# A piece of the experts' second layer and a block of products put later in the first steps of an attention loop

## The chip, the cores and the metric

The kernel runs on all 8 cores of one Trainium2 chip. Each core works on its own quarter of one batch entry and nothing is exchanged between cores. The metric is the time on the device in microseconds (us) of the slowest core; lower is better.

## What is computed

The input is x of 2 x 2048 tokens x 128. It is normalised per token (xn), and the result is x + attention(xn) + experts(xn):

```python
q = split(xn @ q_w.T + q_b, 16) / sqrt(8)      # 16 heads of 8 numbers
k = split(xn @ k_w.T + k_b, 16);  v = split(xn @ v_w.T + v_b, 16)
ctx = softmax(q @ k.T) @ v;       attn = ctx @ out_w.T + out_b
scores = softmax(xn @ gate_w.T + gate_b)       # 8 experts, top 2
for e in range(8):
    gate  = (how often e is among the top 2) * (sum of the top 2 scores)
    inter = xn @ wi.T + bi + (xn @ lora_A[e].T) @ lora_B[e].T
    out  += gate * (relu(inter) @ wo.T + bo)
```

Since all experts share wi and wo, a token needs two hidden vectors of 512 (one for each expert chosen). Their sum goes through wo once. wo is applied in four pieces, one for each chunk of 128 of the 512 hidden numbers.

## The kernel before

**Tiling.** A core owns 512 queries and reads all 2048 keys of its batch entry. Each head is gone through in 8 steps (STEPS) of two key tiles of 128, so the loop has 16 x 8 = 128 steps (NSTEP). Engines run lists written out by hand; they meet by semaphores alone, and each engine takes its list strictly in order.

**A step t of the loop on TensorE (PE)** issues, in this order:
1. `max_scores(t + 16)`: two matmuls (L842) into one of two PSUM buffers, the scores of a unit of 128 queries x 1024 keys, only to find each query's maximum. VectorE (DVE) reduces each unit (L573), 128 in all. The matmuls of unit m wait until the reduction of unit m - 2 is done. Units 0 to 15 come in pairs ahead of the loop; a head has 8 units, and the first unit of an even head also waits for the load of two heads' keys (`kM`, L311).
2. `scores(2t)` and `scores(2t + 1)`: two matmuls (L898), each into one bank of a ring of three. A bank is free when the exponential three earlier is done. ScalarE (ACT) takes one exponential for each (L718), into 12 buffers of `probs`.
3. `second(f)` in the first steps: the piece f of the experts' second layer, four products of 128 x 128 into the bank `psO` (L874). The last piece tells ScalarE, whose `read_y` (L702) copies the sum out.
4. `products(u)`: the four matmuls (L918, eight passes) that multiply the probabilities of step u with the values and add them into the same bank `psO`. They lag two steps behind the scores (PV_LAG). Ahead of the first one, PE waits for `read_y` and clears the bank with a matmul on zeros (L912).
5. at the fourth step of each head `visit(h + 1)`: a small matmul (L858) turns the maxima of the next head into rows; ScalarE copies them (`read_rows`, L688), and GpSimd (POOL) sends them by two DMAs (L449) into the rows of `qM` that the next head's scores read.

`products` and `visit` use the same bank, hence the wait of the third block of each head for `m_rows_ready`.

**Ahead of the loop** eight groups each issue two units of maxima and then up to two entries of EXPERTS, the experts' first layer and the start of the second. `second(0)` and `second(1)` are its last two entries, in groups 7 and 8.

**On ScalarE** the list for a step is: the exponential of the first half; in step s = 3 `read_rows`; the exponential of the second half; and after step Y_STEP `read_y`. **On GpSimd** the two operations that finish the experts' output with `read_y`'s copy (L463, L465) stand ahead of `send_rows(1)`.

```python
for k in range((STEPS + LEAD) // 2):           # ahead of the loop, 8 groups
    max_scores(2 * k)
    max_scores(2 * k + 1)
    ...
    for do, which in EXPERTS[2 * k:2 * k + 2]:
        work[do](which)
```

Of the kernel before, what the change touches and what calls it, by code (L numbers as in the profile page):

```python
# [30 lines left out]
H = 16  # L31
# [37 lines left out]
VISIT = 3  # L69
FIRST_VISIT, ROWS_BEHIND = 5, 4  # L70
NEB = 3
WARM, WARM_AGAIN = 18, 3
Y_STEP = 1
TAIL = NSTEP - STEPS - LEAD + 2
A_AT = {NSTEP - 5: (0, 1), NSTEP - 2: (1, 2)}
PV_LAG = 2
# [8 lines left out]
def key_tile(s, half):  # L85

    return (2 * (s // GT) + half) * GT + s % GT
# [17 lines left out]

def due_at(t):

    return range(t - PV_LAG if t > PV_LAG + 1 else 0, t - PV_LAG + 1) if t > PV_LAG else ()


def ring_order():

    order = []
    for t in range(NSTEP):
        order += [(t, 2 * t), (t, 2 * t + 1)]
    used, bank_of, after = {b: -1 for b in range(NEB)}, {}, {}
    for k, (t, n) in enumerate(order):
        if t == TAIL:
            for b in (NEB, NEB + 1):
                used.setdefault(b, -1)  # L120
        b = min(used, key=lambda c: (used[c], c))
        bank_of[n], after[n] = b, order[used[b]][1] if used[b] >= 0 else None
        used[b] = k
    return bank_of, after


def program(nc, io):
    with ExitStack() as ctx:
# [105 lines left out]
        def share(t, q):  # L234

            return t.rearrange("p (a b c) -> p b a c", a=GT // NQ, b=NQ)[:, q]
# [6 lines left out]

        EXPERTS = [("base", 1), ("fill", "am0"), ("fill", "am1"), ("low_rank", 0), ("low_rank", 1), ("base", 2),
                   ("low_rank", 2), ("low_rank", 3), ("base", 3), ("low_rank", 4), ("low_rank", 5), ("low_rank", 6),
                   ("low_rank", 7), ("second", 0), ("second", 1)]
        bank_of, bank_after = ring_order()

        def ring(n):
# [370 lines left out]
        def _(act):  # L620
# [62 lines left out]
            def read_rows(h):  # L683

                act.wait_ge(visited, h + 1)
                if h >= 2:
                    act.wait_ge(rows_loaded[h % 2], 16 * 2 * (h // 2))
                act.copy(m_rows[h % 2][:], rows_at(h) if h else z_bank(1)[0:V0, 0:P]).then_inc(m_rows_ready, 1)  # L688
# [10 lines left out]
            def read_y():  # L699

                act.wait_ge(y_ready, 1)
                act.copy(y[:], y_bank).then_inc(y_read, 1)  # L702
# [8 lines left out]
            for t in range(NSTEP):  # L711
                h, s = divmod(t, STEPS)
                for half in range(2):
# [7 lines left out]
                    if half == 0 and s == VISIT and h + 1 < H:  # L721
                        read_rows(h + 1)
                if t == Y_STEP:
                    read_y()
# [13 lines left out]
        def _(pe):  # L738
# [131 lines left out]
            def second(f):  # L870

                pe.wait_ge(h_ready, f + 1)
                for j in range(GT):
                    mm = pe.matmul(y_bank[:, j, :], hT[:, f, j * P:(j + 1) * P], wo[:, f, :], start=(f == 0 and j == 0),  # L874
                                   stop=(f == FC - 1), skip_group_check=True)
                if f == FC - 1:
                    mm.then_inc(y_ready, 1)
# [11 lines left out]
            def scores(n):  # L889
                t, half = divmod(n, 2)  # L890
                h, s = divmod(t, STEPS)
                if s == 0 and half == 0:
                    pe.wait_ge(rows_loaded[h % 2], 16 * 2 * (h // 2 + 1))
                if n == 0:
                    pe.wait_ge(z_read, len(ORDER))
                take_bank(n)
                rows = slice(HALF * half, HALF * half + DOTS + NPART)
                pe.matmul(ring(n), kM[rows, h, s * P:(s + 1) * P], qM[rows, h, :],  # L898
                          start=True, stop=True).then_inc(scores_ready, 1)

            def products(u):

                h, s = divmod(u, STEPS)
                pe.wait_ge(exp_done, 2 * (u + 1))
                first, last = h % 2 == 0 and s == 0, h % 2 == 1 and s == STEPS - 1
                if s == VISIT - PV_LAG + 1 and h + 1 < H:
                    pe.wait_ge(m_rows_ready, h + 2)
                if u == 0:
                    pe.wait_ge(v_zeroed, 2)
                    pe.wait_ge(y_read, 1)  # L910
                    pe.wait_ge(ones_set, 2)
                    pe.matmul(psO[:], zeros_bf[:], ones_bf[:, 0:TQ], start=True, stop=True)  # L912
                if first and h:
                    pe.wait_ge(acc_saved, h // 2)
                for g in range(PG):
                    half, q = divmod(g, NQ)
                    w0 = VODD * (h % 2)
                    mm = pe.matmul(tiled(psO[32 * g:32 * g + VROWS, 0:HQ]), v_aug[:, key_tile(s, half), h // 2, w0:w0 + VROWS],  # L918
                                   share(probs[:, (2 * u + half) % NPB, :], q), start=first, stop=last, skip_group_check=True)
                mm.then_inc(pv_done, 1)  # L920
# [7 lines left out]
            for t in range(NSTEP):  # L928
                h, s = divmod(t, STEPS)
                if unit_at(t) is not None:  # L930
                    max_scores(unit_at(t))
                if t == TAIL:
                    pe.wait_ge(m_done, NMAX)
                scores(2 * t)
                scores(2 * t + 1)
                if t <= Y_STEP:
                    second(FC - 1 - Y_STEP + t)
                for u in due_at(t):
                    products(u)
                if s == VISIT and h + 1 < H:  # L940
                    visit(h + 1)
                if t in A_AT:
                    project_pairs(*A_AT[t])
            products(NSTEP - 2)
            products(NSTEP - 1)
            project_pairs(2, GT)
            pe.wait_ge(loaded["w_end"], 16)
# [58 lines left out]
```

## Time and profile before

| | |
|---|---|
| time before, median of 3 runs | 201.22 us (201.14 to 201.54) |
| the profiled execution | 200.89 us |
| its span on the slowest core (core 1) | 199.0 us; the other cores 197.6 to 198.7 |
| granted TensorE clock, mean of a core | 0.998 to 1.000 |
| busy PE, DVE, ACT, POOL | 188.7, 173.4, 162.9, 87.5 us |

The span runs from a core's first instruction to its last. The 1.9 us between span and time lie around it. Times of instructions below count from the span's start. In the pages, PE is the matmul side of TensorE and PEld its weight loads; a busy PE may still be waiting inside its pipeline, so the starts of instructions say more than the busy share.

### The profile page before, as it was taken

What the parts mean: (1) busy time and instruction counts of PE and PEld (TensorE: products, weight loads), DVE (VectorE), ACT (ScalarE), POOL (GpSimd) and SP (SyncE); (2) the same over time, 40 slices, a digit from 0 to 9 for tenths busy, and PEclk for the clock granted to TensorE, in tenths of its full rate; (3) what the DMA queues carried; (4) which work ended last, traced back from release to release, by engine and by line L of the source; (5) the groups of instructions that cost most, each with busy time, mean ns of one, the idle gap of its engine ahead of it and who ended that gap; (6) DMA issues with size and microseconds to landing.
All of it is one profiled execution on the core that took longest, in us unless ns stands there. A gap on an engine that the chain in (4) does not pass through costs nothing.

```text
span 199.0 us, 4869 instructions; the slowest of 8 cores (197.6 to 199.0 us)
## 1 busy us (share of the span) xinstructions
PE 188.7 (95%) x1759; PEld 74.5 (37%) x1759; DVE 173.4 (87%) x223; ACT 162.9 (82%) x324; POOL 87.5 (44%) x230
## 2 busy tenths in 40 slices
PE   6997889988999999999999999999999999998992
PEld 6864633355333333333333333233333333332342
DVE  4698599987899999999999999999999999954514
ACT  4186633326899999999999999999999999999972
POOL 1460393975725273428334632734283336322002
PEclk9999999999999999999999999999999999999999
DMA  6753469970050405324150000000000000000001
GB/s 142 152 189 64 123 184 280 271 176 15 1 122 3 117 5 130 67 61 90 47 112 12 13 5 2 1 18 3 3 6 13 2 1 16 1 0 18 2 3 53
DMA packets 12780, 12.56 MB, mean 63 GB/s; under 512 B 2484, under 2 KB 11668, under 8 KB 12756
## 3 DMA queue, kind: packets, MB, share of 16 engines
q1 hardware_dynamic: 11588, 12.01, 23.8%
q8 instruction: 14, 0.23, 0.5%
q0 software_dynamic: 1024, 0.11, 0.4%
q10 hardware_dynamic: 144, 0.13, 0.2%
q14 instruction: 10, 0.08, 0.2%
HBM read 7.29 MB, written 4.19 MB: 58 GB/s over the span
## 4 chain that ended last, share of the span: by engine, by line
PE 76%; SPq 10%; DMA 5%; ACT 3%; issue 2%; DVE 2%; POOL 1%; POOLq 0%; ACTq 0%
PE psO L918 34%; PE psM L842 18%; PE psE L898 15%; SPq L298 8%; PE psO L783 3%; DMA kM<-k_slots 2%; ACT probs L718 2%; DMA qM<-m_rows 2%; SPq L311 1%; PE psM L766 1%; PE psE L748 1%; SPq L307 1%; DMA k_slots<-parts 1%; PE psM L926 1%; PE psM L898 1%
## 5 line engine op out<-in xcount | busy, mean ns | idle before, releaser
L573 DVE TENSOR_REDUCE pmax<-psM 128x1 f32<-128x1024 f32 x128 | 147.2, 1218 | 4.4 <-PE psM L842 4.0
L718 ACT ACTIVATE probs<-psE 128x512 f32<-128x512 f32 x244 | 130.0, 598 | 7.2 <-PE psE L898 4.2
L918 PE MATMUL psO<-probs,v_aug 128*30 128x256 f32 x1024 | 81.2, 390 | 0.9 <-ACT x L709 0.3
L898 PE MATMUL psE<-qM,kM 51*128 51x512 bf16 x244 | 51.1, 379 | 0.7 <-DMA qM<-m_rows 0.5
L842 PE MATMUL psM<-kM,qM 48*128 48x512 bf16 x256 | 49.2, 386 | 2.1 <-DMA kM<-k_slots 1.6
L449 POOL DMA_DIRECT2D qM<-m_rows x32 | 18.7, 585 | 45.4 <-ACT m_rows L688 45.4
L918 PEld LDWEIGHTS psO<-probs,v_aug 128*30 128x30 f32 x1024 | 20.2, 106 | 35.8 <-issue 27.0
L842 PEld LDWEIGHTS psM<-kM,qM 48*128 48x128 bf16 x256 | 12.3, 92 | 50.8 <-issue 41.3
L898 PEld LDWEIGHTS psE<-qM,kM 51*128 51x128 bf16 x244 | 21.6, 94 | 15.3 <-ACT probs L718 8.9
L411 POOL TENSOR_SCALAR rowmax<-pmax 128x1 f32<-128x1 f32 x64 | 17.4, 278 | 21.4 <-DVE pmax L573 20.4
L441 POOL TENSOR_TENSOR sums<-x 30x256 f32<-30x256 f32 x12 | 8.7, 725 | 0.9
L695 ACT ACTIVATE hs<-psE,w_ffn 128x512 f32<-128x512 f32 x6 | 4.1, 687 | 5.1 <-PE psE L867 5.1
L783 PE MATMUL psO<-ident 128*128 128x128 f32 x36 | 5.9, 342 | 1.6 <-POOL ident L368 1.6
L480 POOL TENSOR_TENSOR xn<-xn 128x128 f32<-128x128 f32 x3 | 1.4, 451 | 13.6 <-ACT xn L732 13.5
L426 POOL TENSOR_TENSOR hT<-hs 128x512 f32<-128x512 f32 x4 | 5.1, 1267 | 3.9 <-ACT hs L695 3.9
L718 ACT ACTIVATE probs<-psM 128x512 f32<-128x512 f32 x12 | 6.7, 605 | 0.0
L605 DVE TENSOR_TENSOR xn<-psM,y_tok 128x256 f32<-128x256 f32 x2 | 0.8, 424 | 6.4 <-PE psM L926 6.4
L783 PEld LDWEIGHTS psO<-ident 128*128 128x128 f32 x36 | 5.8, 256 | 1.6 <-POOL ident L368 1.6
L867 PE MATMUL psE<-amT,w_ffn 128*128 128x512 f32 x12 | 6.3, 618 | 0.0
L509 DVE TENSOR_SCALAR xn<-x,mv,rstd 128x128 f32<-128x128 f32 x16 | 4.5, 364 | 1.9 <-POOL rstd L376 1.9
L391 POOL TENSOR_TENSOR am<-ga,mask 128x512 f32<-128x512 f32 x2 | 2.1, 1056 | 9.0 <-DVE mask L556 5.8
L627 ACT COPY xnT<-psE 128x512 f32<-128x512 f32 x4 | 2.3, 586 | 4.1 <-PE psE L748 4.1
(127 smaller groups left out, 148.4 us busy)
## 6 DMA issues: line engine op xcount, KB each, us to landing
kM<-k_slots SPq DMA_DIRECT2D x32, 96.0 KB, 3.0
qM<-q_slots SPq DMA_DIRECT2D x16, 96.0 KB, 2.8
k_slots<-parts SPq DMA_DIRECT2D x4, 336.0 KB, 3.5
x<-in_x SPq DMA_DIRECT2D x4, 256.0 KB, 5.6
k_slots<-parts SPq DMA_DIRECT2D x4, 224.0 KB, 3.5
w_ffn<-in_w_ffn SPq DMA_DIRECT2D x1, 834.0 KB, 9.8
qM<-m_rows POOLq DMA_DIRECT2D x32, 3.0 KB, 1.7
k_slots<-parts SPq DMA_DIRECT2D x4, 112.0 KB, 4.1
```

The source lines that it names most:

```text
L298: sp.dma_start(dst[rows, a:b, t0:t0 + G], src).then_inc(stored[r][g], 16)
L411: pool.tensor_scalar(rowmax[:, i, qt:qt + 1], pmax[:, i, qt, 0:1], pmax[:, i, qt, 1:2], None, ALU.max).then_inc(rowmax_ready, 1)
L426: pool.tensor_tensor(hT[:, f, :], hs[f % 2][0][:], hs[f % 2][1][:], ALU.add).then_inc(h_ready, 1)
L441: pool.tensor_tensor(share(out[:], q), group(src, q), group(moved[q], q), ALU.add).then_inc(sums_ready, 1)
L449: pool.dma_start(qM[r:r + NPART, h, :].rearrange("n (t q) -> n t q", q=P), m_rows[h % 2][:]).then_inc(rows_loaded[h % 2], 16)
L573: dve.tensor_reduce(pmax[:, h % 2, qt, c:c + 1], psM[:, m % 2, :, :], AX.XY, ALU.max).then_inc(m_done, 1)
L718: act.activation(probs[:, n % NPB, :], ring(n), ACT.Exp).then_inc(exp_done, 1)
L783: pe.matmul(dst[:, 0:P], ident[:], ident[:], start=True, stop=True)
L842: mm = pe.matmul(psM[:, m % 2, half, :], qM[rows, h, qt * P:(qt + 1) * P], kM[rows, h, c * G:(c + 1) * G], start=True, stop=True)
L867: pe.matmul(z_bank(f), lora_b[:, f * P:(f + 1) * P], amT[s][:], start=False, stop=(s == 1), skip_group_check=True).then_inc(z_ready, 1)
L898: pe.matmul(ring(n), kM[rows, h, s * P:(s + 1) * P], qM[rows, h, :], start=True, stop=True).then_inc(scores_ready, 1)
L918: mm = pe.matmul(tiled(psO[32 * g:32 * g + VROWS, 0:HQ]), v_aug[:, key_tile(s, half), h // 2, w0:w0 + VROWS], share(probs[:, (2 * u + half ...
```

## The change

Ahead of the loop, `second(1)` is taken out of EXPERTS, so that group 8 has none. Y_STEP goes from 1 to 2: steps 0, 1 and 2 now issue pieces 1, 2 and 3 (before: steps 0 and 1 issued pieces 2 and 3), and ScalarE's `read_y` stands after the exponentials of step 2, not of step 1. `due_at` gives step 3 the block of products 0 alone (before: 0 and 1), and step 4 the blocks 1 and 2 (before: 2). From step 5 on it is as before. The wait for `m_rows_ready` in head 0 moves from block 2 to block 1, since block 1 now comes after the visit.

```diff
-Y_STEP = 1
+Y_STEP = 2
...
 def due_at(t):
-    return range(t - PV_LAG if t > PV_LAG + 1 else 0, t - PV_LAG + 1) if t > PV_LAG else ()
+    return {PV_LAG + 1: (0,), PV_LAG + 2: (1, 2)}.get(t, (t - PV_LAG,)) if t > PV_LAG else ()
...
-                   ("low_rank", 7), ("second", 0), ("second", 1)]
+                   ("low_rank", 7), ("second", 0)]
...
-                if s == VISIT - PV_LAG + 1 and h + 1 < H:
+                if s == VISIT - PV_LAG + (h > 0) and h + 1 < H:
                     pe.wait_ge(m_rows_ready, h + 2)
```

## Rows read from the trace of the kernel before

**Rows 1.** Windows of core 1: stretch, then its length, busy by engine, PEclk, DMA share, GB/s.
```profile
60.00:100.00 40.00, 39.91 (x425) 12.70 (x417) 39.96 (x36) 38.77 (x77) 18.91 (x53) 1.00 0.28 65
196.00:199.00 3.00, 0.00 (x0) 0.00 (x0) 0.23 (x1) 0.00 (x0) 0.05 (x1) 1.00 0.26 87
```

**Rows 2.** Waits of core 1, 52 to 185 us: total us, times, longest.
```profile
PEld psM L842 <- DVE pmax L573: 5.0, 12, 0.4
...
DVE pmax L573 <- PE psM L842: 0.6, 1, 0.6
```

**Rows 3.** Timeline of core 1, PE: start, us, engine, line, operation, [idle before <- releaser].
```profile
42.99 1.16 PE L874 MATMUL psO<-w_ffn,hT 128*128 128x128 f32 x8
45.22 0.39 PE L842 MATMUL psM<-kM,qM 48*128 48x512 bf16 x2 [1.07 <-DMA kM<-k_slots]
...
45.76 1.16 PE L874 MATMUL psO<-w_ffn,hT 128*128 128x128 f32 x8
46.85 0.39 PE L842 MATMUL psM<-kM,qM 48*128 48x512 bf16 x2
...
47.39 1.16 PE L874 MATMUL psO<-w_ffn,hT 128*128 128x128 f32 x8
48.48 0.39 PE L842 MATMUL psM<-kM,qM 48*128 48x512 bf16 x2
48.71 0.38 PE L898 MATMUL psE<-qM,kM 51*128 51x512 bf16 x2
48.93 0.38 PE L842 MATMUL psM<-kM,qM 48*128 48x512 bf16 x2
...
49.77 0.39 PE L898 MATMUL psE<-qM,kM 51*128 51x512 bf16 x1 [0.25 <-ACT probs L718]
50.09 0.39 PE L912 MATMUL psO<-ones_bf,zeros_bf 3*128 3x512 bf16 x1
50.41 1.07 PE L918 MATMUL psO<-probs,v_aug 128*30 128x256 f32 x16
51.29 0.22 PE L858 MATMUL psO<-ident_bf,m_parts 128*12 128x128 bf16 x1
51.44 0.39 PE L842 MATMUL psM<-kM,qM 48*128 48x512 bf16 x2
...
52.55 0.39 PE L842 MATMUL psM<-kM,qM 48*128 48x512 bf16 x2
...
53.74 0.39 PE L842 MATMUL psM<-kM,qM 48*128 48x512 bf16 x2
```

**Rows 4.** Timeline of core 1, ACT.
```profile
48.58 0.59 ACT L702 COPY y<-psO 128x512 f32<-128x512 f32 x1
49.12 1.57 ACT L718 ACTIVATE probs<-psE 128x512 f32<-128x512 f32 x3
51.58 0.26 ACT L688 CAST m_rows<-psO 12x128 bf16<-12x128 f32 x1 [0.88 <-PE psO L858]
```

**Rows 5.** Timeline of core 1, DVE.
```profile
51.88 12.64 DVE L573 TENSOR_REDUCE pmax<-psM 128x1 f32<-128x1024 f32 x11 [0.61 <-PE psM L842]
```

**Rows 6.** Timeline of core 1, POOL.
```profile
49.32 1.04 POOL L463 TENSOR_TENSOR y<-y,vs 128x512 f32<-128x512 f32 x1 [1.56 <-ACT y L702]
50.43 1.28 POOL L465 TENSOR_TENSOR y_tok<-y,xob 128x512 f32<-128x512 f32 x1
52.12 1.16 POOL L449 DMA_DIRECT2D qM<-m_rows  x2 [0.41 <-ACT m_rows L688]
```

**Rows 7.** Core 1, 50 to 185 us: landing times of the DMAs of L449.
```profile
DMA to landing us min/median/max: 1.6/1.7/3.7
```

**Rows 8.** Timeline of core 2: PE around the loop's start, and DVE.
```profile
44.23 1.16 PE L874 MATMUL psO<-w_ffn,hT 128*128 128x128 f32 x8
45.35 0.39 PE L842 MATMUL psM<-kM,qM 48*128 48x512 bf16 x2
...
43.98 2.36 DVE L573 TENSOR_REDUCE pmax<-psM 128x1 f32<-128x1024 f32 x2
```

## The prediction

> **What bounds the kernel now.** I read the windows first, then the waits, then the timelines of the first steps engine by engine, and last the start of the loop on the other cores.
>
> In the windows the reader sees three engines that all look full: in the 40 us from 60 on PE is busy for 39.91, DVE for 39.96, ACT for 38.77 [rows 1]. So busy shares do not say who leads, and the waits must. From 52 to 185 us DVE waits for PE only once, for 0.6 us, and PE's weight loads wait for DVE 12 times, 5.0 us in all [rows 2]. PE and DVE are coupled within a few hundredths of a step. What matters is how much DVE lags behind PE, since only such a backlog could swallow a later PE. DVE's reduction of step 4 starts at 51.88, 0.44 after PE issued its matmuls (51.44), and the 11 reductions from there take 12.64, so 1.14 each ((12.64 - 1.22) / 10, one lasting half of 2.36 plus the overlap, 1.22). Two more put the one of step 6 at 54.16; PE's matmuls of step 6 start at 53.74, plus the same 0.44 is 54.18 [rows 3, 5]. The backlog there is nothing: a PE that comes later to step 6 shifts DVE by the same amount. ACT has 1.2 us in 40 to spare, and takes its work from PE. I therefore read PE as the leader of the first steps, and count when it starts step 6.
>
> **The start of the loop.** On core 1, the slowest, `second(1)` runs from 42.99 and PE then waits 1.07 us for the keys, until 45.22 [rows 3]. Taking the piece out lengthens this wait and brings nothing: 0. On the seven others the loop follows at once; on core 2 step 0 starts at 45.35, 1.12 after the piece [rows 8]. That looks like 1.12 us to win, but the matmuls of unit 16 also wait for the reduction of unit 14. DVE starts that at 43.98, and two take 2.36, so it ends at 45.20 (one is 1.22); with 0.05 for the signal, step 0 starts at 45.25. The gain on core 2 is 0.10, then. I take 0 for core 1, and 0.1 for the others, which lie at least 0.3 us below it and so do not set the time. As bounds: 0 and 0.1.
>
> **Steps 0 and 1.** Each still holds one piece, of another number. 45.22 to 46.85 and 46.85 to 48.48 are 1.63 each [rows 3], as before. Change 0; step 2 starts at 48.48.
>
> **Step 2.** Before, it holds no piece and takes 0.45 (48.48 to 48.93). With a piece it takes the 1.63 of its neighbours: +1.18. Step 3 starts at 50.11.
>
> **Step 3.** Before it lasts from 48.93 to 51.44, 2.51 us, and holds a stall: its second score matmul waits for an exponential until 49.77, and the zero matmul starts at 50.09, 1.16 after the step's start, where without a wait maxima and scores take 0.54 (45.22 to 45.76) [rows 3]. After the change the exponential has been done by 49.72 (its start, 49.12, is not touched by `read_y`, for its scores came only then), so this stall is gone: PE would be at the zero matmul at 50.65. What is late next is `read_y`. Before, it starts 1.19 after the last piece began (48.58 after 47.39) [rows 3, 4]; the last piece now begins at 48.48 + 0.54 = 49.02, so the sum is there at 50.21. ACT is free at 50.20, the end of the second of three exponentials from 49.12 (half a microsecond apart, 0.59 each). The copy of 0.59 ends at 50.80, and PE goes on at 50.85: 0.20 of waiting. Then 0.32 for the zeros (50.09 to 50.41), 0.44 for one block (two take 50.41 to 51.29), 0.15 for the visit (51.29 to 51.44): step 4 starts at 51.76, 1.65 after step 3 did. Change -0.86, of which 0.44 is the block that left and 0.42 is stall. Queued behind the wait for `read_y` on PE are block 0, the visit and so the rows of head 1.
>
> **Step 4.** One block more: +0.44. Its blocks need the rows copied by ACT: the visit starts at 51.61, ACT starts its copy 0.29 after it and takes 0.26 [rows 3, 4], so it is done at 52.16, and block 1 is due at 51.76 + 0.54 = 52.30. That cover is thin, 0.14 us; without it the cost would be what is missing, and I bound it by the 0.26 of a copy. The step takes 1.11 + 0.44 = 1.55 and ends at 53.31.
>
> **Step 5.** Before it takes 1.19 (52.55 to 53.74), 1.11 being a step without a wait (51.44 to 52.55); the excess is a wait for an exponential that came late behind the copy of the rows. Now PE comes 0.76 later and that exponential 0.3 later: the wait is gone, -0.08. Step 6 starts at 54.42, where it started at 53.74.
>
> **GpSimd and the rows of head 1.** The copy of the sum ends 1.63 us later (50.80 for 49.17). GpSimd starts 0.15 after it, at 50.95, and the two operations of 1.04 and 1.28 [rows 6] bring it to 53.34, so the rows of head 1 go out at 53.40 and not at 52.12. The second of the two DMAs is issued 0.6 later, at 54.0, and lands after 1.7, at 55.7; the scores of step 8 need it at 54.42 + 2 x 1.11 + 0.22 = 56.86. It is hidden with 1.2 us to spare. The slowest landing of this kind took 3.7 [rows 7]: 57.7, a stall of 0.8. I take 0 and keep 0.8 for the range. SP's next load waits for the same rows, and is for heads 4 and 5, many steps away: 0.
>
> **The sum.** 0 + 0 + 1.18 - 0.86 + 0.44 - 0.08 = +0.68 us at step 6. From there each step does the same work in the same order with the same waits, and no engine holds a backlog, so the delay stays to the end. The profiled execution of 200.89 becomes 201.57. The median of the runs shown lies 0.33 above it, so I forecast 201.22 + 0.68 = 201.9.
>
> **The clock, a rule of the skill.** The change leaves PE without a matmul on core 1 from about 43.06 to 45.22, 2.2 us, where it stood for 1.07. The rows show the granted clock still at 1.00, the upper level of 2.4 GHz, in the last 3 us of the span, when PE does nothing [rows 1]. So I take no change of clock. The Trainium skill, "TensorE: Matmul & The Clock Gate", section "HAM oscillation — how this bites in real kernels", says that an engine that waits long enough for data is set back to its half rate and begins its next work cold; no row of this kernel shows that happen inside the loop, and by the rule the sum would grow by the rival below.
>
> **Rivals.**
> 1. *The delay is swallowed later; no change.* DVE is busy for 39.96 of 40 us [rows 1], which speaks for DVE as the one that paces; then a PE that is late at step 6 costs only what exceeds DVE's backlog. Against it: that backlog is nothing by the two starts above. A backlog of 0.3 and more would decide for it; the time would be about 201.4.
> 2. *Faster: the loop starts earlier.* Seven cores start the loop right behind the piece that goes, and if step 0 could follow unit 15 at once, they would win 1.12 and lose 0.68: 201.22 - 0.44 = 200.8. It decides if the slowest core has its keys and its reduction of unit 14 before 44.6. Against it: 45.22 for the keys on core 1, 45.20 for the reduction on core 2 [rows 3, 8].
> 3. *Slower by more: the rows come late.* Block 1 waits for the copy, up to 0.26, or step 8 waits for the DMAs, up to 0.8. With 0.4 as the middle: 202.3.
> 4. *The clock falls in the longer wait.* At half rate the PE work doubles; were it so for three steps of 1.63, 4.9 us would be added: 206.8.
>
> **How the numbers follow.** Forecast of 201.9 as worked out (own range 201.6 to 202.1): 0.68. Rival 1: 0.13. Rival 2: 0.06. Rival 3: 0.11. Rival 4: 0.02. A measurement here can tell 0.2%, 0.4 us, from no change. Slower (forecast, 3 and 4): 0.81; same (1): 0.13; faster (2): 0.06. The range of 8 in 10 reaches from rival 1's time to rival 3's, 201.3 to 202.4: the start's 0.1 and a little backlog below, the late rows above.
>
> **What would show it.** On core 1: step 0 at about 45.2 with a wait of some 2.2 us ahead of it; step 3 about 1.18 later than before relative to step 0; a wait of 0.2 for the copy ahead of the zero matmul in place of one for the exponential; step 6 at 54.4, 9.2 after step 0 and not 8.5; from there to the end the same distance as before. On core 2: step 0 earlier by 0.1 alone, released by DVE. I am wrong if step 0 starts much earlier on the slowest core, if step 6 is later but the end is not, or if step 8 waits for the rows.

## The result and the profile after

| | before | after |
|---|---|---|
| median | 201.12 us (200.76 to 201.54, 8 runs) | 201.93 us (201.51 to 202.91, 8 runs) |
| ratio to before | | 1.0045, 95% interval 1.0028 to 1.0063 |
| spans of the cores | 197.6 to 199.0 | 198.8 to 200.5 |
| step 0 to step 6 on PE, by core | 8.52 or 8.53 on all | 9.38 on cores 0, 1, 2, 7; 9.47 to 9.49 on cores 3 to 6 |
| step 6 to step 111, by core | 120.10 to 120.23 | 120.11 to 120.44 |
| step 111 to the first matmul of L954 | 19.07 to 19.40 | 19.07 to 19.13 |

The changed kernel is slower by 0.45%, 0.9 us (0.6 to 1.3); the two medians lie 0.8 apart. Ratios, here and below, leave out the executions that ran in a slower state of the chip, and the counts of executions below leave out the four of over 209 us, while medians keep them all. The last three rows of the table are differences between starts of matmuls. All of the loss lies in the first six steps. Behind them nothing moved: the stretches up to the end are as long as before on most cores, and the few tenths by which single cores differ are there in both kernels. Here are those steps on the slowest core of after, core 3; they answer to [rows 3].

Timeline of after, core 3, PE (start, us, engine, line, operation, [idle before <- releaser]):
```profile
44.45 0.75 PE L842 MATMUL psM<-kM,qM 48*128 48x512 bf16 x4
46.25 0.39 PE L842 MATMUL psM<-kM,qM 48*128 48x512 bf16 x2 [1.05 <-DVE pmax L573]
...
49.51 0.39 PE L842 MATMUL psM<-kM,qM 48*128 48x512 bf16 x2
49.73 0.38 PE L898 MATMUL psE<-qM,kM 51*128 51x512 bf16 x2
50.05 1.16 PE L874 MATMUL psO<-w_ffn,hT 128*128 128x128 f32 x8
51.13 0.39 PE L842 MATMUL psM<-kM,qM 48*128 48x512 bf16 x2
51.36 0.38 PE L898 MATMUL psE<-qM,kM 51*128 51x512 bf16 x2
52.17 0.37 PE L912 MATMUL psO<-ones_bf,zeros_bf 3*128 3x512 bf16 x1 [0.43 <-ACT y L702]
52.47 0.64 PE L918 MATMUL psO<-probs,v_aug 128*30 128x256 f32 x8
52.93 0.22 PE L858 MATMUL psO<-ident_bf,m_parts 128*12 128x128 bf16 x1
53.08 0.39 PE L842 MATMUL psM<-kM,qM 48*128 48x512 bf16 x2
...
54.62 0.39 PE L842 MATMUL psM<-kM,qM 48*128 48x512 bf16 x2
...
55.72 0.39 PE L842 MATMUL psM<-kM,qM 48*128 48x512 bf16 x2
```

The reader is to see three things. Ahead of step 0 there is now a wait of 1.05 us where piece 1 stood, and it ends with a reduction on VectorE (from 44.45 to 46.25 it is 1.80; before, on core 2, 1.80 with the piece in it). Step 2, from 49.51 to 51.13, holds a piece and is as long as its neighbours. And in step 3 PE no longer waits for an exponential, but for the copy of the sum, by `[0.43 <-ACT y L702]`.

The same stretch on ScalarE and GpSimd, which answers to [rows 4, 6], after, core 3:
```profile
50.15 1.09 ACT L718 ACTIVATE probs<-psE 128x512 f32<-128x512 f32 x2 [0.54 <-PE psE L898]
51.24 0.59 ACT L702 COPY y<-psO 128x512 f32<-128x512 f32 x1
51.78 0.60 ACT L718 ACTIVATE probs<-psE 128x512 f32<-128x512 f32 x1
53.21 0.26 ACT L688 CAST m_rows<-psO 12x128 bf16<-12x128 f32 x1 [0.84 <-PE psO L858]
```
```profile
51.97 1.04 POOL L463 TENSOR_TENSOR y<-y,vs 128x512 f32<-128x512 f32 x1 [2.08 <-ACT y L702]
53.09 1.27 POOL L465 TENSOR_TENSOR y_tok<-y,xob 128x512 f32<-128x512 f32 x1
54.30 1.16 POOL L449 DMA_DIRECT2D qM<-m_rows  x2
```

The rows of head 1 leave by two DMAs, at 54.30 and 54.92, each lands after 1.7, and step 8 does not wait for them. DVE, which answers to [rows 5], now has a gap ahead of the unit of step 4 and another ahead of that of step 5, and from there reductions without a gap (after, core 3):
```profile
53.51 1.22 DVE L573 TENSOR_REDUCE pmax<-psM 128x1 f32<-128x1024 f32 x1 [0.72 <-PE psM L842]
55.05 5.75 DVE L573 TENSOR_REDUCE pmax<-psM 128x1 f32<-128x1024 f32 x5 [0.32 <-PE psM L842]
```

### The profile page after: what moved, and what is told of

It is laid out like the page before. It is cut to its first block, busy times and chain, and to the rows that moved or that the text cites. A ratio compares the mean times of both kernels' runs of the same rounds, so it can differ in the third digit from the quotient of the medians.

```text
span 200.5 us, 4869 instructions; the slowest of 8 cores (198.8 to 200.5 us)
## 1 busy us (share of the span) xinstructions
PE 189.5 (94%) x1759; PEld 75.3 (38%) x1759; DVE 173.5 (87%) x223; ACT 162.9 (81%) x324; POOL 87.4 (44%) x230
## 4 chain that ended last, share of the span: by engine, by line
PE 73%; DVE 7%; ACT 7%; issue 4%; DMA 3%; POOL 3%; SPq 2%; ACTq 0%
PE psO L918 32%; PE psM L842 19%; PE psE L898 14%; ACT probs L718 5%; DVE pmax L573 3%; PE psE L867 2%; DMA x<-in_x 2%; SPq L298 2%; PE psO L874 2%; DMA kM<-k_slots 1%; POOL rstd L376 1%; DVE xn L509 1%; DVE stats L500 1%; PE psE L748 1%; POOL hT L426 1%
## 5 line engine op out<-in xcount | busy, mean ns | idle before, releaser
L449 POOL DMA_DIRECT2D qM<-m_rows x32 | 18.7, 584 | 44.8 <-ACT m_rows L688 44.8
L783 PE MATMUL psO<-ident 128*128 128x128 f32 x36 | 7.1, 390 | 1.6 <-POOL ident L368 1.6
L783 PEld LDWEIGHTS psO<-ident 128*128 128x128 f32 x36 | 6.9, 301 | 1.6 <-POOL ident L368 1.6
```

The costliest lines, as they stand in the source:

```text
L449: pool.dma_start(qM[r:r + NPART, h, :].rearrange("n (t q) -> n t q", q=P), m_rows[h % 2][:]).then_inc(rows_loaded[h % 2], 16)
L783: pe.matmul(dst[:, 0:P], ident[:], ident[:], start=True, stop=True)
```

## The experiments

Theory: the piece costs what it does because it left a place where PE had nothing else to do, the wait ahead of step 0, for step 2, where PE leads; part of it is given back by a stall of step 3. Rivals: where the blocks of products stand is what costs; the place ahead of the loop was not free; the granted clock takes a part (its upper level, 1.00, is 2.4 GHz, its lower, 0.50, is 1.2 GHz). For each run the starts of PE's matmuls from step 0 to step 6 were taken on all eight cores. Between cores that kept their clock they agree to 0.1 us or better, while times of one kernel spread over 1 us and more, so the verdicts rest on both.

For every execution there is also each core's mean granted clock over its span. It lies at 0.996 and above, or at 0.992 and below, and nothing lies between. In the profiled executions every core of the second kind had a stretch of at least 3.4 us at 0.50 in the midst of its work (3.4 us of 199 make 0.991). Such a core is called fallen below. The kernel before, timed beside the experiments, had one in 9 of 78 executions; where in an execution that was not profiled the stretch lay is not known.

**1. The pieces alone.** The changed kernel with the blocks as before.
```diff
-    return {PV_LAG + 1: (0,), PV_LAG + 2: (1, 2)}.get(t, (t - PV_LAG,)) if t > PV_LAG else ()
+    return range(t - PV_LAG if t > PV_LAG + 1 else 0, t - PV_LAG + 1) if t > PV_LAG else ()
...
-                if s == VISIT - PV_LAG + (h > 0) and h + 1 < H:
+                if s == VISIT - PV_LAG + 1 and h + 1 < H:
```


> Three pieces in steps 0 to 2, but blocks 0 and 1 both in step 3 as before. The kernel before takes 8.52 us from step 0 to step 6, the changed one 9.39 to 9.47. Theory (the piece is what costs; where the blocks stand costs nothing): step 3 is 0.44 longer than in the changed kernel, step 4 is 0.44 shorter, step 5 has the small wait of the kernel before again (+0.08), so 9.45 to 9.55 from step 0 to step 6, and a time 0.8 to 1.0 us above the kernel before (ratio 1.004 to 1.005). Rival (the two blocks in step 4 are what costs): 8.5 to 8.8 and a ratio near 1.000.

Measured: 202.72 us, ratio 1.0062 (1.0033 to 1.0092); 9.46 or 9.47 us from step 0 to step 6 on six cores, 9.52 on another. So the pieces alone carry all of the loss in the steps. On core 3 it was 11.05: there the granted clock was at 0.50 from 46.36 to 49.78. That the ratio is higher than the changed kernel's 1.0045 goes with such falls: 5 of 11 executions had a fallen core, and the median of the other six, 201.95, is 0.8 above that of the kernel before without a fallen core (201.14).

**2. The blocks alone.** The kernel before with the two lines of the blocks changed, and pieces and Y_STEP as before.
```diff
-    return range(t - PV_LAG if t > PV_LAG + 1 else 0, t - PV_LAG + 1) if t > PV_LAG else ()
+    return {PV_LAG + 1: (0,), PV_LAG + 2: (1, 2)}.get(t, (t - PV_LAG,)) if t > PV_LAG else ()
```


> Pieces as before (two in the loop), but block 0 alone in step 3 and blocks 1 and 2 in step 4. Theory: step 3 falls from 2.51 to 2.07, step 4 rises from 1.11 to 1.55, step 5 loses its wait of 0.08; 8.44 us from step 0 to step 6 against 8.52, and a time equal to before or 0.1 us lower (ratio 0.9995 to 1.000). Rival (the order of the blocks costs): 8.8 to 9.4 and a ratio of 1.002 to 1.004.

Measured: 201.19 us, ratio 0.9993 (0.9975 to 1.0011), and 8.44 on all eight cores. PE on core 4:
```profile
48.75 0.38 PE L842 MATMUL psM<-kM,qM 48*128 48x512 bf16 x2
48.97 0.38 PE L898 MATMUL psE<-qM,kM 51*128 51x512 bf16 x1
49.59 0.39 PE L898 MATMUL psE<-qM,kM 51*128 51x512 bf16 x1 [0.25 <-ACT probs L718]
...
50.83 0.39 PE L842 MATMUL psM<-kM,qM 48*128 48x512 bf16 x2
...
52.37 0.39 PE L842 MATMUL psM<-kM,qM 48*128 48x512 bf16 x2
...
53.48 0.39 PE L842 MATMUL psM<-kM,qM 48*128 48x512 bf16 x2
```
Steps 3, 4 and 5 start at 48.75, 50.83 and 52.37, so step 3 is 2.08 and step 4 is 1.54: one block, 0.44, went over from the one to the other. Step 5 is 1.11 and has lost its wait. The rival on the blocks is out; alone they give 0.08 back.

**3. No piece ahead of the loop.** The kernel before with piece 1 left out.
```diff
-                   ("low_rank", 7), ("second", 0), ("second", 1)]
+                   ("low_rank", 7), ("second", 0)]
```


> The kernel before with piece 1 of the second layer left out altogether (so the sum lacks that quarter). Theory (the piece ahead of the loop is hidden behind VectorE's reduction of unit 14 or the keys' DMA): step 0 starts at the same distance from the last pair of maxima ahead of it, 1.80 us, with a wait on VectorE of about 1.05 in place of the piece; time equal to before (ratio 1.000). Rival (the loop would start earlier): up to 1.1 us less, ratio 0.9945.

Measured: 201.34 us, ratio 1.0017 (0.9997 to 1.0038), 8.52 on all cores. On core 4:
```profile
43.36 0.75 PE L842 MATMUL psM<-kM,qM 48*128 48x512 bf16 x4
45.17 0.39 PE L842 MATMUL psM<-kM,qM 48*128 48x512 bf16 x2 [1.05 <-DVE pmax L573]
```
From the last pair of maxima to step 0 it is 45.17 - 43.36 = 1.81, and 1.80 in the kernel before on cores that did not wait for keys (core 2: 45.35 - 43.55). A whole piece is gone and the distance is the same to 0.01. The place ahead of the loop was free, and the rival that the loop would start earlier is out.

**4 and 5. The wait for the copy last.** On PE three waits stand ahead of the zero matmul. In the changed kernel the second is for the copy.
```diff
                     pe.wait_ge(v_zeroed, 2)
-                    pe.wait_ge(y_read, 1)
                     pe.wait_ge(ones_set, 2)
+                    pe.wait_ge(y_read, 1)
```


> The changed kernel with one edit: on TensorE the wait for ScalarE's copy of the sum stands last of the three waits ahead of the zero matmul, not second. In the changed kernel that matmul starts 0.25 to 0.34 us after the copy ends, where a wait that is last elsewhere passes in 0.05. Theory (the wait behind it costs its own issue time): it starts 0.10 to 0.15 us after the copy, step 3 falls from 1.85-1.94 to 1.65-1.75, and the time is 0.1 to 0.2 us below the changed kernel. Rival (a copy by ScalarE out of PSUM simply takes so long to be seen): no change of step 3.

Measured: every core 9.27 from step 0 to step 6, but 202.68 us, ratio 1.0082 (1.0048 to 1.0116), which is more than the changed kernel and not less. It was timed a second time, beside the changed kernel itself:

> The changed kernel once more, as the neighbour of the next run on the same chip. It was at a ratio of 1.0045 to the kernel before; I expect 1.004 to 1.006, and 9.38 or 9.47 us from step 0 to step 6.

> The changed kernel with the wait for the copy last, a second time, beside the changed kernel itself. The first time every core's steps 0 to 6 were shorter (9.27 us against 9.38 to 9.47), and yet the time was higher, 202.68. Theory (the steps decide; the first timing lay in the spread of when the cores begin step 0): now 0.1 to 0.2 us below the changed kernel of the same chip, within its noise. Rival (the edit costs something elsewhere): again 0.5 us or more above the changed kernel, with a place in the trace where it goes.

Measured: the changed kernel 201.83 us, ratio 1.0057 (1.0029 to 1.0086); with the wait last 201.83 us, ratio 1.0032 (1.0016 to 1.0048), again 9.27 on six cores and 9.29 on a seventh; the eighth, core 5, had its clock at 0.50 from 45.76 to 52.59 and took 12.51. ACT and PE of the first of the two runs, core 4:
```profile
50.39 0.59 ACT L702 COPY y<-psO 128x512 f32<-128x512 f32 x1
```
```profile
50.28 0.39 PE L842 MATMUL psM<-kM,qM 48*128 48x512 bf16 x2
50.51 0.38 PE L898 MATMUL psE<-qM,kM 51*128 51x512 bf16 x2
51.12 0.37 PE L912 MATMUL psO<-ones_bf,zeros_bf 3*128 3x512 bf16 x1 [0.23 <-ACT y L702]
```
The copy ends at 50.98 and the zero matmul starts at 51.12, 0.14 later; in the changed kernel it is 0.25 on four cores and 0.34 on the others. So the order of the waits is worth 0.11 to 0.20 in the trace, as the theory had it. The traces also record the semaphore instructions that stand on TensorE's list for such waits. In the changed kernel there are two behind the copy: on core 3 of the first profile the copy ends at 51.83, they run at 51.86 and 52.07, the weight load follows at 52.14 and the matmul at 52.17. With the wait last one is left behind the copy: on core 4 it runs at 51.01, with the load at 51.09 and the matmul at 51.12. In the time this can't be told: of two timings one lies above the changed kernel and one level with it. Part of the first is the clock. In 5 of its 8 executions a core had fallen, and each time the slowest core was a fallen one; in the profiled one of them core 0 was at 0.50 from 27.1 to 30.4, long before the edited place, and began step 0 at 46.52, 1.0 to 2.4 us after the others. But the three executions without a fallen core took 202.28, 202.58 and 202.90, and why they were high stays open. In the second pair of timings, without fallen cores, the changed kernel had a median of 201.68 and the other 201.73.

**6. A piece less in the loop.** The changed kernel without piece 1, so that step 0 holds none and the sum lacks that quarter.
```diff
-                if t <= Y_STEP:
+                if 0 < t <= Y_STEP:
```


> The changed kernel without piece 1, so that step 0 holds none and steps 1 and 2 hold pieces 2 and 3 (the sum lacks that quarter). Theory (a piece costs what PE cannot hide behind VectorE): step 0 cannot be shorter than one reduction, since the matmuls of step 1 wait for unit 15: 1.13 us in place of 1.63, so 8.88 to 8.97 from step 0 to step 6, and a time 0.5 below the changed kernel. Rival (a piece costs its own 1.09 wherever it stands in the loop): step 0 takes 0.54, 8.3 to 8.4 in all, 1.1 below the changed kernel and 0.2 below the kernel before.

Measured: a median of 204.03 us in six executions (202.34 to 205.41), ratio 1.0123 (1.0071 to 1.0175). Less work, and yet slower than the changed kernel beside it, by 1.3 us if one goes by the ratios (1.0123 and 1.0057) and by 2.2 if by the medians. In the profiled execution the cores fall into two groups: 8.81 us from step 0 to step 6 on cores 3 to 6, and 10.34 to 10.46 on cores 0, 1, 2 and 7. The windows of a core of each group show why (stretch, length, busy PE, PEld, DVE, ACT, POOL, PEclk, DMA share, GB/s); core 2, then core 3:
```profile
44.00:46.30 2.30, 0.90 (x6) 0.25 (x4) 2.30 (x3) 0.33 (x1) 1.57 (x4) 1.00 0.39 118
46.40:49.70 3.30, 3.30 (x14) 2.12 (x16) 2.19 (x2) 1.74 (x4) 2.28 (x6) 0.50 0.02 5
49.80:54.00 4.20, 3.86 (x38) 1.81 (x38) 2.98 (x3) 3.05 (x7) 1.90 (x2) 1.00 0.00 0
```
```profile
44.00:46.30 2.30, 1.19 (x8) 0.35 (x6) 2.17 (x3) 0.04 (x1) 1.86 (x4) 1.00 0.52 134
46.40:49.70 3.30, 3.02 (x23) 2.12 (x24) 3.30 (x4) 2.74 (x6) 2.27 (x6) 1.00 0.02 5
```
From 46.4 to 49.7 core 2 was granted 0.50, that is 1.2 GHz in place of 2.4, and got 14 matmuls done where core 3 got 23. In its timeline the piece of that stretch takes 2.07 and not 1.16:
```profile
45.34 0.39 PE L842 MATMUL psM<-kM,qM 48*128 48x512 bf16 x2 [1.05 <-DVE pmax L573]
45.56 0.39 PE L898 MATMUL psE<-qM,kM 51*128 51x512 bf16 x2
46.38 0.61 PE L842 MATMUL psM<-kM,qM 48*128 48x512 bf16 x2 [0.43 <-DVE pmax L573]
...
47.35 2.07 PE L874 MATMUL psO<-w_ffn,hT 128*128 128x128 f32 x8
```
Before the fall the engine had waited 1.05, done four matmuls, and waited 0.43 again. The cores whose clock stayed had the same two waits, so these do not bring the fall by themselves; what decides is not shown. On those cores step 0 took 1.04, until the reduction of unit 15 was done, and the whole 8.81: 0.57 below the 9.38 of the changed kernel, not the 1.09 of a piece. So for the path the theory held, a little under the 8.88 that it gave, and its rival did not. The forecast of the time missed, and what made the time is the clock: all six executions had fallen cores, from two to six of them, 21 in all.

**7 and 8. The empty place filled.** Four matmuls of the identity, as much PE work as a piece, into a free bank in the slot that piece 1 left: once in the kernel of experiment 6, once in the changed kernel. Both were timed on another chip than the other experiments, beside the kernel before, so their ratios are compared and not their times.
```diff
                 for do, which in EXPERTS[2 * k:2 * k + 2]:
                     work[do](which)
+                if k == (STEPS + LEAD) // 2 - 1:
+                    pe.wait_ge(z_read, ORDER.index((2, 1)) + 1)
+                    warm(psE[:, 1, :], 4)
```


> The run before it in which step 0 held no piece (and the sum lacked that quarter), now with four matmuls of the identity, as long as a piece, in the slot ahead of the loop, where they write a free bank. Without them the granted clock fell to 0.50 for 3.4 us on four of eight cores between step 0 and step 2, and those took 10.4 us from step 0 to step 6 where the others took 8.81. Theory (the clock falls because PE has so little to do in the wait ahead of step 0 and in step 0): no core falls, 8.81 on all, the start of step 0 unchanged, and a time 0.3 us above the kernel before, ratio 1.001 to 1.003 in place of 1.012. Rival (the fall has another cause): cores fall as before, ratio 1.01 and more.

> The changed kernel with the same four matmuls of the identity in the slot ahead of the loop, which is the one that piece 1 left. Theory (the slot is free, and what costs is the piece in step 2, not the clock): step 0 starts at the same distance from the last pair of maxima (1.80 us), 9.38 or 9.47 us from step 0 to step 6, and the time of the changed kernel, ratio 1.004 to 1.006. Rival 1 (the clock falls in a share of the executions of the changed kernel and makes up part of its cost): ratio 1.001 to 1.003. Rival 2 (the slot is not free): ratio 1.009 and more.

Measured: the kernel of experiment 6 with the filling, 201.69 us, ratio 1.0033 (1.0007 to 1.0059) in place of 1.0123, and 8.81 or 8.82 on all eight cores of the profiled execution, where no clock fell. Core 2:
```profile
43.56 1.16 PE L783 MATMUL psE<-ident 128*128 128x128 f32 x8
44.69 0.39 PE L842 MATMUL psM<-kM,qM 48*128 48x512 bf16 x2
...
45.73 0.39 PE L842 MATMUL psM<-kM,qM 48*128 48x512 bf16 x2 [0.43 <-DVE pmax L573]
...
47.37 0.39 PE L842 MATMUL psM<-kM,qM 48*128 48x512 bf16 x2
```
More work on PE, and by the ratios 1.8 us less time. The two short waits are down to one: step 0 follows the filling at once, and the 0.43 of step 1 is still there. In the 12 executions a core had fallen in two (203.63 and 203.05), one core each time, against all six without the filling. So it makes falls rare and does not rule them out. The kernel of experiment 6 was not timed on this chip; the kernel before had a fallen core in 3 of 23 executions here and in 6 of 55 on the other chip, so nothing speaks for a chip less prone to it.

The changed kernel with the filling took 201.81 us, ratio 1.0035 (1.0010 to 1.0060), with 9.38 or 9.39 on all cores. Its interval overlaps those of the changed kernel alone (1.0045 in the first timing, 1.0057 in the second), and fallen cores are as rare: 1 of 11 executions with the filling, 2 of 16 without. That the filling is free there is shown; that it saves anything is not.

**9. The block into the stall.** The kernel before, with the zero matmul and block 0 between the two score matmuls of step 3, blocks 1 and 2 in step 4, and the wait for the copy last.
```diff
+    return {PV_LAG + 1: (), PV_LAG + 2: (1, 2)}.get(t, (t - PV_LAG,)) if t > PV_LAG else ()
...
                 scores(2 * t)
+                if t == PV_LAG + 1:
+                    products(0)
                 scores(2 * t + 1)
```


> Pieces as in the kernel before; in step 3 the zero matmul and block 0 stand between the two score matmuls, that is in the place where PE waits for an exponential; blocks 1 and 2 in step 4. Theory (step 3 holds a stall of 0.6 us that a block can fill): step 3 falls from 2.51 to 1.65-1.75, step 4 is 1.54, 8.0 to 8.1 from step 0 to step 6 against 8.52, and a time 0.4 us below the kernel before, ratio 0.9975 to 0.9985. Rival (ScalarE, whose exponentials of step 3 come later, then holds up step 5 or 6): 8.4 to 8.6 and a ratio of 1.000.

Measured: 200.82 us, ratio 0.9983 (0.9969 to 0.9996), 8.23 on seven cores and 8.26 on one. Core 3:
```profile
48.54 0.38 PE L842 MATMUL psM<-kM,qM 48*128 48x512 bf16 x2
48.76 0.38 PE L898 MATMUL psE<-qM,kM 51*128 51x512 bf16 x1
49.07 0.39 PE L912 MATMUL psO<-ones_bf,zeros_bf 3*128 3x512 bf16 x1
49.38 0.64 PE L918 MATMUL psO<-probs,v_aug 128*30 128x256 f32 x8
49.95 0.39 PE L898 MATMUL psE<-qM,kM 51*128 51x512 bf16 x1
50.27 0.22 PE L858 MATMUL psO<-ident_bf,m_parts 128*12 128x128 bf16 x1
```
No wait is left in step 3. It is faster than both kernels, by 0.3 us against the one before, as the steps say (8.52 - 8.23), and none of its 12 executions had a fallen core. Step 3 takes 1.88 and not the 1.65 to 1.75 expected, because each change between kinds of matmul costs: 0.31 from the lone score matmul to the zeros and 0.32 from the second one to the visit, against 0.22 from one pair to the next (48.54 to 48.76), and a block with a score matmul behind it takes 0.57 (49.38 to 49.95) where one with the visit or another block behind it takes 0.44 to 0.46 (52.47 to 52.93 above).

## Why the prediction was right, and where a step of it was off

The forecast of 201.9 met a median of 201.93, and the chain of steps behind it is the one that the traces show. That it met it so closely is in part luck. The sum of 0.68 was 0.18 to 0.27 short of the 0.86 to 0.95 in the steps, and it was put on a median of 201.22 from three executions, where eight gave 201.12. Step by step:

- **The bound.** PE leads the first steps and no engine holds a backlog at step 6: shown. The delay at step 6 is there at the end: from step 6 to the span's end it is 144.8 to 145.3 us on the cores of both kernels.
- **The start of the loop.** 0, as taken for core 1; the 0.1 that the other cores were to gain did not come. On core 1 of after, though, the wait of 2.2 us for the keys that was to show it did not come either: its step 0 waited 1.05 for VectorE like the others, and it was core 4 that waited for keys, 1.62. Which core waits for keys changes from one execution to the next (core 1 before, core 4 after, core 5 in experiment 3). The reduction of unit 14 ends at 46.10 on core 3 and step 0 starts at 46.25, so the signal takes 0.15 to move PE, not the 0.05 assumed. That is no property of VectorE's signal: in experiment 6, on core 3, step 1 starts at 46.68, 0.06 after the reduction of unit 15. What differs is that step 0 waits for several semaphores and has a semaphore instruction of its own ahead of the weight load (46.14, load at 46.22), while in step 1 the load itself waits. Before, the piece ended just when that signal came: experiment 3 shows no difference.
- **Step 2.** +1.18 forecast; 0.45 became 1.63, +1.18.
- **Step 3.** This is the term that was mis-sized: -0.86 forecast, 2.52 became 1.85 or 1.94, so -0.67 or -0.58. The wait for the copy did take the place of the wait for the exponential, and the copy started 1.19 after the piece as worked out (51.24 after 50.05). What was wrong is what lies between the copy's end and the zero matmul: 0.05 assumed, 0.25 to 0.34 measured. The 0.05 came from a score matmul whose weight load itself waits. Experiments 4 and 5 show that 0.11 to 0.20 of it is the other wait standing behind; the 0.14 that remains is with one semaphore instruction ahead of the load, as at step 0.
- **Steps 4 and 5.** +0.44 and -0.08 forecast. Measured 1.54 for 1.11, +0.43, and 1.11 for 1.19, -0.08. The rows were there in time, and experiment 2 shows the same two numbers by themselves.
- **GpSimd and the rows.** Hidden, as forecast. On core 3 the second half of the rows landed at 56.6, 1.6 us before step 8's scores (55.72 + 2 x 1.11 + 0.22 = 58.16), where 1.2 were forecast.
- **The sum.** 1.18 - 0.67 + 0.43 - 0.08 = 0.86 where four cores show 9.38, 0.95 on the others.

Rival 1 (swallowed later) and rival 2 (an earlier start) are out by the trace and by experiment 3. Rival 3 did not happen. Rival 4, the clock, was given 2 in 100, and the changed kernel's cores show no fall between step 0 and step 6, in the first profile nor in that of the run beside experiment 5. The executions that were not profiled say the same: none of the eight behind the 201.93 had a fallen core. So the clock is no part of the loss there. In the second timing 2 of 8 had one, 202.85 and 203.27 us, and they are among what lifts its ratio to 1.0057.

But the reason given for dismissing the rival, a clock still up in the last 3 us of the span, was too weak. It was read on core 1 alone: on core 3 of the same trace the clock fell at 196.83, 2.8 us after the end of its last matmul and before the span's end. And inside the loop much shorter waits were followed by a fall, on one core of eight with the pieces alone, on one in the second run of the wait moved last, and on four in experiment 6. The first two had a piece in step 0 and one longer wait ahead of it, for their keys:
```profile
44.87 0.39 PE L842 MATMUL psM<-kM,qM 48*128 48x512 bf16 x2 [1.35 <-DMA kM<-k_slots]
```
```profile
45.08 0.39 PE L842 MATMUL psM<-kM,qM 48*128 48x512 bf16 x2 [1.29 <-DMA kM<-k_slots]
```
Behind these waits the clock fell at 46.36 and 45.76. All of these have the empty place ahead of step 0; but it was empty without a fall between step 0 and step 6 in the profiles of experiments 3 and 4 and of the changed kernel, where core 4 waited as long as 1.62. So a fall is likelier behind such a wait and not certain. The size of the rival was too large as well: a fall cost 1.56 us (10.37 for 8.81), and 3.2 where it lasted twice as long (12.51 for 9.27), not 4.9.

The Trainium skill, "TensorE: Matmul & The Clock Gate", section "HAM oscillation — how this bites in real kernels", has an engine that is kept waiting fall to its half rate and start the next work cold. By that rule, the traces of experiment 6 agree in part: a stretch at 0.50 follows two waits close together, but the first matmuls behind the 1.05 still ran at the full rate (a pair in 0.39 at 45.34), and only those behind the 0.43 did not (0.61 at 46.38).

## What to carry to other kernels

Before moving work out of the time ahead of a loop, look at what the loop's first instruction waits for: here it was another engine's reduction, so 1.09 us of TensorE work cost nothing there, and 0.86 to 0.95 net in a step where TensorE leads. A stall that the moved work was to fill must be priced with what becomes late next, down to the order of the waits: put the one that comes last in time last in the list. And an idle place on TensorE is not only lost time: work of no use in it brought 1.8 us back in a kernel that waited twice in a row, and nothing that can be told in one that waited once. When timings of one kernel spread, look at each core's mean clock in each execution before giving the spread to the edit.

## What the runs showed of the hardware that was not expected

- A kernel with a piece of work less was slower (ratio 1.0123 against 1.0057): the granted TensorE clock fell to 0.50 for 3.4 us on four of eight cores of the profiled execution, behind waits of 1.05 and 0.43, and 21 of 48 cores had fallen in its six executions. Matmuls of no use ahead of the loop, as long as a piece, brought 1.0033, with 2 of 96 cores fallen.
- With one more wait behind it, the wait for ScalarE's copy let the next matmul start 0.25 or 0.34 us after the copy; as the last of the waits, 0.14 on all cores and in both runs.
- What a signal takes until the waiting matmul starts goes with how the wait stands on TensorE's list, not with the engine that sends it. Where the weight load itself waits: 0.05 behind an exponential of ScalarE (before, 49.72 to 49.77), 0.06 behind a reduction of VectorE (experiment 6, step 1). With one semaphore instruction ahead of the load: 0.15 behind a reduction, 0.14 behind a copy.
